# Summing expert outputs per token in HBM with accumulating indirect DMAs, in place of a store per tile and a gather per token

**Trace summary.** One profiled execution on the slowest core, in us unless ns is written; L12 is line 12 of the kernel. 1 busy time (PEld: TensorE's weight loads), 2 busy tenths in 40 slices (PEclk: granted clock), 3 DMA queues, 4 the chain that ended last, 5 costly groups with the idle time before them and its releaser, 6 DMA issues.

```text
span 1195.3 us, 21335 instructions
## 1 busy us (share of the span) xinstructions
PE 1045.6 (87%) x6536; PEld 880.4 (74%) x6537; DVE 821.9 (69%) x1811; ACT 587.7 (49%) x1691; POOL 514.0 (43%) x611
## 2 busy tenths in 40 slices
PE   2877989988988988988988999865899999988988
PEld 1855777877877877867877877764688888866866
DVE  3583876786776886776887787788544444457988
ACT  2033775676776775766775787545111111111322
POOL 2044373273273273373273373515433333316664
PEclk9577997998998998998998999665899999999999
DMA  9522131130141130130120114143454555449998
GB/s 258 245 88 55 36 27 28 45 44 21 48 30 32 52 39 19 54 37 19 54 38 10 28 19 141 37 143 97 150 164 161 165 160 167 160 155 300 387 360 297
DMA packets 66938, 130.55 MB, mean 109 GB/s; under 512 B 13992, under 2 KB 23368, under 8 KB 65640
## 3 DMA queue, kind: packets, MB, share of 16 engines
q1 hardware_dynamic: 49280, 93.66, 26.0%
q0 software_dynamic: 17584, 35.94, 10.9%
HBM read 76.67 MB, written 52.90 MB: 108 GB/s over the span
## 4 chain that ended last, share of the span: by engine, by line
PE 57%; DVE 17%; ACT 11%; issue 5%; POOL 4%; DMA 3%; SPq 2%; POOLq 0%; another core or an unknown queue 0%; DVEq 0%; ACTq 0%
PE O L801 7%; PE work L676 6%; PE sg L973 6%; PE sg L975 5%; PE sg L974 5%; PE work L693 4%; DVE PT L1356 4%; ACT PT L1082 4%; PE work L694 3%; PE work L695 3%; PE cb L676 3%; DVE NM L1337 3%; PE sg L762 3%; DVE DP L1501 2%; PE sg L763 2%
## 5 line engine op out<-in xcount | busy, mean ns | idle before, releaser
L1082 ACT ACTIVATE PT<-sg,NM 128x512 f32<-128x512 f32 (+3 forms) x256 | 135.0, 534 | 186.8 <-DVE NM L1337 186.8
L801 PE MATMUL O<-V,CTS 128*128 128x64 f32 x1280 | 180.2, 284 | 0.0
L577 POOL TENSOR_SCALAR KG<-KRX,onehot 24x512 fp32r<-24x512 f32 x64 | 127.5, 2003 | 120.3 <-PE sg L779 117.5
L801 PEld LDWEIGHTS O<-V,CTS 128*128 128x128 f32 x1280 | 173.5, 205 | 2.3
L1356 DVE SCALAR_TENSOR_TENSOR PT<-GT,RR,PT 128x512 f32<-128x512 f32 (+3 forms) x256 | 171.4, 690 | 2.3
L1337 DVE TENSOR_REDUCE NM<-sg 128x1 f32<-128x512 f32 (+3 forms) x256 | 115.8, 473 | 42.4 <-PE sg L764 38.6
L1093 ACT ACTIVATE GT<-sg,NMG 128x512 f32<-128x512 f32 (+3 forms) x256 | 135.7, 541 | 10.8 <-PE sg L779 10.1
L1207 ACT ACTIVATE XGTH<-work 128x512 fp32r<-128x512 f32 x72 | 43.1, 599 | 189.9 <-PE work L676 189.9
L762 PE MATMUL sg<-K,QT 128*128 128x512 f32 (+3 forms) x256 | 106.0, 414 | 26.6 <-ACT PT L1082 24.4
L1681 DVE TENSOR_SCALAR stage<-sg,GG 128x512 f32<-128x512 f32 x72 | 54.0, 751 | 108.7 <-PE sg L975 55.5
L973 PE MATMUL sg<-DPH,XGTH 128*128 x288 | 121.7, 423 | 5.6 <-DVE XGTL L1670 5.2
(11 more groups left out here) (230 smaller groups left out, 2531.6 us busy)
## 6 DMA issues: line engine op xcount, KB each, us to landing
y_d<-stage SPq DMA_DIRECT2D x72, 256.0 KB, 2.0
X<-in_L_attn_x SPq DMA_DIRECT2D x32, 256.0 KB
xn_d<-XN SPq DMA_DIRECT2D x32, 256.0 KB, 2.0
upd_d<-CTS SPq DMA_DIRECT2D x8, 1024.0 KB, 11.1
stage<-upd_d SPq DMA_DIRECT2D x16, 512.0 KB, 4.8
FA<-ao_d SPq DMA_DIRECT2D x32, 256.0 KB, 5.1
FX<-in_L_attn_x SPq DMA_DIRECT2D x32, 256.0 KB, 4.8
out<-FO SPq DMA_DIRECT2D x32, 256.0 KB, 4.5
```

The costliest lines, as they stand in the source:

```text
L577: pool.tensor_scalar(KG[g % 2][0:24, :], KRX[n % 2][0:24, :], onehot[0:24, h:h + 1], None, ALU.mult) \
L801: last = pe.matmul(O[:, i, :], CTS[:, g % 2, o:o + P], V[:, n % 3, j, h // REP, :], start=j == 0, stop=j == i)
L1082: act.activation(PT[g % 2][:, OFF[i]:OFF[i] + w], SG[bank][:, at_:at_ + w], ACT.Exp, bias=NM[:, g % 2, i:i + 1], accum_out=LS[:, g % 2, 0, ...
```

**Old kernel.**

| what | before |
|---|---|
| median of 3 runs | 1189.38 us (1187.5 to 1195.67) |
| the profiled execution's own time | 1196.98 us |
| its span in the profile | 1195.3 us |
| granted clock of TensorE, mean | 0.916 |
| busy over the span: PE, DVE, ACT, POOL | 1045.6, 821.9, 587.7, 514.0 us |
| chain that ended last: PE, DVE, ACT, POOL, DMA | 57, 17, 11, 4, 3% |

**Reference program.**

```python
xn = _layernorm(x)                       # 4096 tokens of 512
s = attention(xn, Wq, Wk, Wv, head_scales) @ Wo
logits = clip(xt @ gate_w.T, -50, 50)
top_w, top_idx = top_k(logits, 2)
rw = softmax(top_w)
# per token: rw[0] * (W + D[e0]) xn  +  rw[1] * (W + D[e1]) xn,
# D[e] scattered from (softmax(expert_atom_weights) @ atoms) * sigmoid(importance)
g = silu(ffn)
return x + s * g
```

**Patch.** Each finished tile is added from YG to z_d, a table with one row of 512 per token, by an indirect DMA with `compute_op=ADD`. Its indices are the list of tokens that the gather uses. Padding entries point to 128 spare rows past the last token, in z_d and in xn_d; a constant input fills the lists with those. Each add waits for the one before it. z_d is zeroed by 33 plain stores, issued during attention. The output stage loads one row of z_d per token by a plain transfer, and ScalarE takes the SiLU of it; the gathers, their indices and VectorE's addition are gone, as are y_d and its stores. The gather of tile t + 4 now stands ahead of the add of tile t in GpSimd's program.

```diff
@@ SyncE
+            def zero_rows(m):
+                sp.dma_start(z_d[m * P:(m + 1) * P, :], ZT[:]).then_inc(z_zeroed, 16)
...
                     traffic(t)
+                    zero_rows(t - NI)
...
-            with sp.Fori(0, NJ // 2) as q:
...
-                    sp.wait_ge(yg_made, made[k])
-                    sp.dma_start(y_d[bass.ds(row[k], P), :], YG[k]).then_inc(y_out[k], 16)
...
+            sp.wait_ge(z_added, 16 * NJ)
+            for k in range(FS):
+                sp.dma_start(FZ[k][:], z_d[k * P:(k + 1) * P, :]).then_inc(fz_in[k], 16)
...
+                    sp.wait_ge(g_made, made[k])
+                    sp.dma_start(FZ[k][:], z_d[bass.ds(row[k], P), :]).then_inc(fz_in[k], 16)
@@ GpSimd
+            pool.wait_ge(z_zeroed, 16 * (NT + 2))
+
+            def gather(q, k):
+                t = q * 4 + k
+                pool.wait_ge(xg_read, t + 1)
+                pool.tensor_copy(GI[k][:], TLI[:, t:t + 1] if isinstance(t, int) else TLI[:, bass.ds(t, 1)]) \
+                    .then_inc(gi_made, 1)
+                pool.wait_ge(gi_made, t + 1)
+                pool.sem_inc(passed, 1)
+                pool.indirect_dma_start(
+                    out=XG[k], out_offset=None, in_=xn_d,
+                    in_offset=bass.IndirectOffsetOnAxis(ap=GI[k][:, 0:1], axis=0)).then_inc(xg_in[k], 16)
+
+            def add_rows(q, k):
+
+                t = q * 4 + k
+                if not (isinstance(q, int) and t == 0):
+                    pool.wait_ge(z_added, q * 64 + 16 * k)
+                pool.tensor_copy(GJ[k % 2][:], TLI[:, t:t + 1] if isinstance(t, int) else TLI[:, bass.ds(t, 1)]) \
+                    .then_inc(gj_made, 1)
+                pool.wait_ge(gj_made, t + 1)
+                pool.wait_ge(yg_made, t + 3)
+                pool.sem_inc(passed, 1)
+                pool.indirect_dma_start(
+                    out=z_d, out_offset=bass.IndirectOffsetOnAxis(ap=GJ[k % 2][:, 0:1], axis=0),
+                    in_=YG[k % 2], in_offset=None, compute_op=ALU.add).then_inc(z_added, 16)
+
+            for k in range(4):
+                gather(0, k)
+            for k in range(4):
+                gather(1, k)
+                add_rows(0, k)
+            with pool.Fori(1, NJ // 4 - 1) as q:
                 for k in range(4):
...
+                    gather(q + 1, k)
+                    add_rows(q, k)
+            for k in range(4):
+                add_rows(NJ // 4 - 1, k)
...
-            with pool.Fori(0, NT // FS) as q:
...
-                    for m in range(TOPK):
-                        pool.indirect_dma_start(
-                            out=FY[k][m][:], out_offset=None, in_=y_d,
-                            in_offset=bass.IndirectOffsetOnAxis(ap=FI[k][m][:, 0:1], axis=0)).then_inc(fy_in[k], 16)
@@ ScalarE
-                    act.wait_ge(z_made, q * FS + (k + FS + 1))
-                    act.activation(FO[k][:], FO[k][:], ACT.Silu).then_inc(g_made, 1)
+                    act.wait_ge(fz_in[k], q * 16 + 16)
+                    act.wait_ge(out_out[k], q * 16 + 16)
+                    act.activation(FO[k][:], FZ[k][:], ACT.Silu).then_inc(g_made, 1)
@@ VectorE
-                dve.wait_ge(y_out[k], q * 16 + 16)
+                if not isinstance(q, int) or q > 0:
+                    dve.wait_ge(z_added, q * 32 + 16 * (k - 1))
                 dve.tensor_scalar(YG[k], SG[k][:], GG[k][:, 0:1], None, ALU.mult).then_inc(yg_made, 1)
...
-                dve.wait_ge(fy_in[k], q * 32 + 32)
-                dve.wait_ge(out_out[k], q * 16 + 16)
-                dve.tensor_tensor(FO[k][:], FY[k][0][:], FY[k][1][:], op=ALU.add).then_inc(z_made, 1)
@@ constants
+    pairs = np.zeros((P, E * CT + E, 2), np.float32)
+    pairs[:, :, 0] = B * T + (np.arange(P)[:, None] * (E * CT + E) + np.arange(E * CT + E)) % P
```

More of the change, by code:

```diff
@@ L101, in build @@
 def build(nc, x, Wq, Wk, Wv, Wo, head_scales, gate_w, ffn_W, atoms, expert_atom_weights, importance,
-          mask_idx, c_ident, c_rope, c_dirs, c_onehot, c_rows, out):
-    xn_d = nc.dram_tensor("xn_d", (B * T, C), F32, kind="Internal").ap()
+          mask_idx, c_ident, c_rope, c_dirs, c_onehot, c_rows, c_pairs, out):
+    xn_d = nc.dram_tensor("xn_d", (B * T + P, C), F32, kind="Internal").ap()
     ao_d = nc.dram_tensor("ao_d", (B * T, C), F32, kind="Internal").ap()
-    y_d = nc.dram_tensor("y_d", (NJ * P, C), F32, kind="Internal").ap()
+    z_d = nc.dram_tensor("z_d", (B * T + P, C), F32, kind="Internal").ap()
     pair_d = nc.dram_tensor("pair_d", ((E * CT + E) * P, 2), F32, kind="Internal").ap()
@@ L143, in build @@
         tokn = keep("tokn", [P, NT])
-        LPOS = keep("LPOS", [P, NT, TOPK])
-        IX = keep("IX", [P, NT, E], U32)
         UPD = keep("UPD", [P, NSC, E])
@@ L219, in rb @@
             return keep(name, shape, dt)
-        OH = rb("OH", [P, NT, TOPK, E])
         cnti = rb("cnti", [P, 2, E], I32)
@@ L227, in build @@
         TIX = rb("TIX", [P, 1], I32)
-        posf = rb("posf", [P, NT, TOPK])
-        posi = rb("posi", [P, NT, TOPK], I32)
         cmpj = rb("cmpj", [P, NJ, E])
@@ L242, in build @@
         mhalf = sb("mhalf", [P, 1])
+        ZT = sb("ZT", [P, C])
         at = [0]
@@ L294, in build @@
         GG = [keep(f"GG{k}", [P, 1]) for k in range(2)]
+        GJ = [keep(f"GJ{k}", [P, 1], I32) for k in range(2)]
         XG = [stage[k // 2][:].rearrange("p r e -> p (r e)")[:, k % 2 * C:(k % 2 + 1) * C] for k in range(4)]
@@ L308, in build @@
         WOL = keep("WOL", [P, NC, C], F32R)
-        FI = [[keep(f"FI{k}{m}", [P, 1], I32) for m in range(TOPK)] for k in range(FS)]
-        FY = [[keep(f"FY{k}{m}", [P, C]) for m in range(TOPK)] for k in range(FS)]
+        FZ = [keep(f"FZ{k}", [P, C]) for k in range(FS)]
         FX = [keep(f"FX{k}", [P, C]) for k in range(FS)]
@@ L372, in build @@
         tix_made = sem("tix_made")
-        posi_made = sem("posi_made")
         pl_rows = sem("pl_rows")
@@ L392, in build @@
         y_full = sem("y_full")
-        y_out = [sem(f"y_out{k}") for k in range(2)]
-        fi_made = sem("fi_made")
-        fy_in = [sem(f"fy_in{k}") for k in range(FS)]
+        gj_made = sem("gj_made")
+        z_zeroed = sem("z_zeroed")
+        z_added = sem("z_added")
+        fz_in = [sem(f"fz_in{k}") for k in range(FS)]
         fx_in = [sem(f"fx_in{k}") for k in range(FS)]
@@ L400, in build @@
         s_full = sem("s_full")
-        z_made = sem("z_made")
         g_made = sem("g_made")
@@ L467, in _ @@
                 if i == 0:
-                    sp.wait_ge(zero_made, 1)
-                    sp.dma_start(pair_d.rearrange("(p n) e -> p (n e)", p=P), zsrc[:, 0:(E * CT + E) * 2]) \
-                        .then_inc(zeroed, 16)
+                    sp.dma_start(pair_d.rearrange("(p n) e -> p (n e)", p=P), c_pairs).then_inc(zeroed, 16)
+                    sp.wait_ge(zero_made, 2)
                 for m in (2 * i, 2 * i + 1):
@@ L482, in _ @@
             heads_out(B - 2, 1)
+            for m in range(NT - NI, NT + 1):
+                zero_rows(m)
+            sp.dma_start(xn_d[B * T:B * T + P, :], ZT[:]).then_inc(z_zeroed, 16)
             for k in range(2):
@@ L505, in _ @@
             sp.dma_start(WOR[:], Wo.rearrange("(k p) n -> p k n", p=P)).then_inc(wo_in, 16)
-            with sp.Fori(0, NJ // 2) as q:
-                made = [sp.snap(q * 2 + (k + 3)) for k in range(2)]
-                row = [sp.snap(q * (2 * P) + k * P) for k in range(2)]
-                for k in range(2):
-                    sp.wait_ge(yg_made, made[k])
-                    sp.dma_start(y_d[bass.ds(row[k], P), :], YG[k]).then_inc(y_out[k], 16)
             sp.wait_ge(yg_made, NJ + 2)
@@ L580, in _ @@
             pool.memset(CTS[:], 0.0).then_inc(zero_made, 1)
+            pool.memset(ZT[:], 0.0).then_inc(zero_made, 1)
             pool.memset(maskN[:], 0.0).then_inc(pre["pool"], 1)
@@ L596, in _ @@
             pool.wait_ge(fills, FILLS)
-            pool.sem_inc(z_made, FS)
             pool.sem_inc(xg_read, 4)
@@ L646, in _ @@
             pool.wait_ge(lists_made, LISTS)
-            with pool.Fori(0, NJ // 4) as q:
-                for k in range(4):
[L649 to L652, removed]
-                    pool.indirect_dma_start(
-                        out=XG[k], out_offset=None, in_=xn_d,
-                        in_offset=bass.IndirectOffsetOnAxis(ap=GI[k][:, 0:1], axis=0)).then_inc(xg_in[k], 16)
@@ L657, in _ @@
-            pool.wait_ge(posi_made, 1)
-            for k in range(2):
-                pool.wait_ge(y_out[k], 16 * (NJ // 2 + 1))
-            with pool.Fori(0, NT // FS) as q:
-                for k in range(FS):
-                    pool.wait_ge(z_made, q * FS + (k + 1))
-                    for m in range(TOPK):
[L664 to L668, removed]
-                            out=FY[k][m][:], out_offset=None, in_=y_d,
-                            in_offset=bass.IndirectOffsetOnAxis(ap=FI[k][m][:, 0:1], axis=0)).then_inc(fy_in[k], 16)
+            pool.wait_ge(z_zeroed, 16 * (NT + 2))
@@ L1225, in _ @@
```

(28 more changed lines are left out.)

**Effect.** Run time went up by 16.5%.

| what | before | after |
|---|---|---|
| median | 1188.44 us (1182.1 to 1195.67, 4 runs) | 1383.85 us (1380.45 to 1387.94, 4 runs) |
| ratio, 95% interval | | 1.1651 [1.1599, 1.1703] |
| the profiled execution's own time, and its span | 1196.98, 1195.3 us | 1380.45, 1377.9 us |
| start to the first gather of the experts | 817.0 us | 803.4 us |
| from there to the output stage's first load of expert sums | 256.1 us | 466.9 us |

The kernel became 195 us slower by the medians. The two traces lie 182.6 us apart: the expert stage took 210.8 us more, the output stage 14.6 us less, and what lies ahead of the experts 13.6 us less. (The profiled execution of before, at 1196.98 us, was slower than each of its four timed runs; that of after was the fastest of its four.)

A forecast was written before the change was run, and what follows sets the result against it. TensorE bounded the expert stage before; after, the ordered chain of adds was to bind. The sum was 1189 + 150 (expert stage) - 10 (output stage), about 1330 us, range 1260 to 1410, with 0.94 for slower by over 1%.

The forecast's parts named there:

- the order of the adds binds more than GpSimd's own work: Expert stage: each add waits for the previous landing, a 5.3 us period, more binding than GpSimd's 4.1 us a tile.
- An add of 256 KB: Expert stage: an accumulating transfer must also read what it adds to; landing estimated at 4.3 us, against the gather's 3.4.
- Copy and wait between a landing and the next add: Expert stage, GpSimd: the index copy comes behind the wait for the previous add; copy and wait put at 1.0 us.
- the period: Expert stage: copy and wait plus issue to landing, 5.3 us a tile against 3.2 before.
- the term of 150 us: Expert stage: 5.3 us against 3.2 over 72 tiles costs about 150 us, all on the path.
- GpSimd's own work was put at about 4.1 us a tile: Expert stage: a second copy, wait and issue sequence on GpSimd raises its work from 2.1 to about 4.1 us a tile.
- Some 10 us: Output stage: fewer gathers, reads and VectorE work take a tile from about 3.4 to 3.2 us, some 10 us back.
- the floor of 3.2 us: Output stage: TensorE, busy 38.2 of 40 us, lets a tile fall only to about 3.2 us.
- A lower clock of TensorE: Expert stage: a starved TensorE may be granted a lower clock, which could lengthen single tiles; no size given.
- The rival: Expert stage: adds land within about 2 us, waits overlap, 3.2 us a tile stays; 1178 us, chance 0.03 for within 1%.

**Why the prediction was right in its direction and too small in its size.**

The main cause: each add to the sum in HBM may start only when the one before has landed, and one link of that chain takes 6.1 us (4.86 us of flight and 1.2 us to restart), where TensorE had set 3.2 us a tile. Over 72 tiles that is 72 x 2.9 = 209 us; the trace shows 210.8 us more from the first gather to the first load of the sums. With two tables, so that an add waits only for the one two before it, the kernel took 1278.2 us in place of 1383.85 (its output reads only one of them). With the same waits but no addition it took 1243.7 us. With the adds replaced by the old store it took 1185.9 us, beside 1191.05 us for the kernel before. So the adds are the loss, and nothing else in the change is one that shows. Their order is about 106 us of it. With two tables the kernel still lies 87 us above the kernel before, and there GpSimd's own sequence sets the pace: a gather and an add take it 4.7 us a tile, 72 x 1.5 = 108 us above 3.2, and its trace shows 108.1 us more from the first gather to the first load of the sums.

The forecast step by step:

- That the order of the adds binds more than GpSimd's own work was right. GpSimd waited 1.4 us a tile for the landing, and releasing the order brought 106 us at once, down to GpSimd's own pace.
- An add of 256 KB was estimated to land after 4.3 us; it landed after 4.8. This term of the sum was too small. The estimate put 0.9 us on top of the gather's 3.4 us for reading the old rows; a scatter without the addition landed in 2.8 us, so the addition itself costs 2.0 us. The Trainium skill, page "DMA: Bandwidth & Descriptors", section "Anatomy of one DMA — SWDGE (gpsimd) path", fits a GpSimd-issued DMA by about 2.0 us plus bytes / 436e3, which for 256 KB is an estimate of 2.6 us. The plain scatter's 2.8 us lies near it, the gather of as many bytes with 3.4 us does so less, and the accumulating scatter's 4.8 us lies 2.2 us above it.
- Copy and wait between a landing and the next add were put at 1.0 us; they took 1.2 us, and the copy is the smaller part. With the copy of the index column moved ahead of the wait for the landing the kernel took 1363.3 us, 21 us less: 0.8 to 1.1 us between a landing and the next issue stay.
- Together the period was forecast as 5.3 us and was 6.1, so the term of 150 us for 72 tiles came to 209. These 59 us are, within a few us, why 1330 us came out as 1384.
- GpSimd's own work was put at about 4.1 us a tile: 4.1 us is what the scatter without addition needed. With the addition it was 4.7 us, as an accumulating issue takes 1.6 us and not the gather's 1.03. The small accumulating scatter of the kernel before already issued in 1.64 us (the median in the row below); I had not put that into the sum. It did not bind here, because the chain was longer.

```profile
L566 POOL DMA_INDIRECT upd_d<-scv,sci x32: 1567/1640/1931, 92.2 to 712.7; - x32
```

- Some 10 us were to come back in the output stage: the trace shows 14.6 us less, with TensorE busy throughout at 3.18 us a tile, so the floor of 3.2 us was right. With the adds replaced by plain stores and the new loads kept, the whole kernel gained only 5 us on the kernel before (ratio 0.9943 [0.9908, 0.9978]).
- A lower clock of TensorE was called possible: its mean granted clock was 0.90 in the expert stage against 0.98. That cost nothing that can be seen, as TensorE was busy only 260 of 380 us and waited for the adds.
- The rival, adds that land within about 2 us so that nothing is lost, did not come about: of the 72 adds none landed in under 4.7 us.

At the end of the chain stood a second, smaller cost that the forecast did not have. The last add but one is in flight when the output stage's first eight loads, 256 KB each, start. The chain of waits of the kernel after, in order of time:

```profile
1249.19 4.81 DMA z_d<-stage,GJ
1254.13 0.76 DVE stage L1677
1255.07 9.32 DMA z_d<-stage,GJ
1264.71 0.52 issue
1265.46 4.83 DMA z_d<-stage,GJ
1270.31 2.64 DMA FZ<-z_d
```

Beside these loads that add took 9.32 us instead of 4.8, which is 4.5 us of the total. In the kernels with two tables, without the addition, and with the copy moved, one transfer that was in flight while these loads were issued also took longest, 6.5 to 9.1 us. That the loads are the cause is not shown: no run moved them, and VectorE's two longest instructions of that stretch start at the same moment.

The serial wait cannot simply be dropped: two experts' tiles may name the same token. The Trainium skill, page "DMA: Bandwidth & Descriptors", section "Rules for kernel authors", says that an accumulating DMA reads its destination and writes it later with nothing holding the bytes in between, so one must wait for the earlier one's semaphore; no run here tried it without. A token's two experts differ, though, so tiles of one expert share no token: only adds of different experts need this order. Waiting at the change of expert alone was not tried either.

**What to carry to other kernels.**

A read-modify-write that must be ordered is a chain of latencies: multiply its flight plus restart by the number of links, and compare that with the time a tile has, before looking at bytes or busy shares. Here the change cut traffic and work in the output stage, and neither was worth a tenth of 72 links of 6.1 us. If such a sum is wanted, first release the order, as two tables did here, and then count the issuing engine's own sequence: two indirect DMAs a tile took 4.1 us of GpSimd without the addition and 4.7 us with it, which is over TensorE's 3.2 us even with no wait at all. With two tables GpSimd no longer waited for a landing in the loop, so a third could not have shortened it. The DMA engines' time is to be counted too: about 3.0 us a tile with the add against 1.6 with the plain scatter (estimates, 63% of 4.7 us and 38% of 4.1 us).

**What the runs showed of the hardware.**

- An indirect scatter of 128 rows of 2 KB landed 2.8 us after its start, and 4.8 us with addition. Its issue took 1.02 us, and 1.6 us with addition.
- Adds to two tables in turn landed after 4.9 us against 4.8, but in the loop they overlapped by only 0.2 us. At the end of the stage an add with a second one beside it for its last 2.2 us landed after 4.86 us.
- Between a semaphore that GpSimd waited for and the start of its next indirect DMA lay 0.8 to 0.9 us where a copy had set it, and 0.8 to 1.1 us where a landing had.
- A copy of one index column shows 0.75 us behind an accumulating issue and 0.19 us behind a plain one. Its record starts 0.55 us before that of the accumulating issue ends, so what it adds to GpSimd's sequence is 0.2 us in both cases.
- An add in flight while eight plain loads of 256 KB were issued took 9.3 us to land; whether the loads delayed it was not tried by itself.
